# Zero sweep and seeds of a swept GRU on 16-bit operands, with both fp32 refills on ScalarE

**Profiler page.** How to read it: one execution, slowest core, us unless ns; L and a number is a source line. 1 busy time by engine, 2 the same in 40 slices (tenths; PEclk the granted TensorE clock), 3 DMA queues, 4 the chain that set the end, 5 groups by cost and what they waited for, 6 DMA issues and landing times.

```text
span 79.5 us, 1714 instructions; the slowest of 8 cores (76.5 to 79.5 us)
## 1 busy us (share of the span) xinstructions
PE 71.5 (90%) x488; PEld 60.6 (76%) x488; DVE 62.3 (78%) x254; ACT 52.7 (66%) x203; POOL 5.8 (7%) x12
## 2 busy tenths in 40 slices
PE   6869954899999999899999999999989999999950
PEld 6757833677887676699999999999977898766820
DVE  0015889887888899999999999999996369988620
ACT  0706563977777799999999999999950288170000
POOL 1004001000000000000000000000000991000000
PEclk9999999955555999999999999999999999999999
DMA  0950850000000000000000000000000000000022
GB/s 2 239 124 16 277 219 0 0 8 8 0 0 0 0 0 0 0 8 0 4 0 0 0 0 8 0 4 0 0 0 4 0 8 0 0 0 0 0 70 74
DMA packets 1343, 2.14 MB, mean 27 GB/s; under 512 B 412, under 2 KB 1204, under 8 KB 1332
## 3 DMA queue, kind: packets, MB, share of 16 engines
q1 hardware_dynamic: 900, 1.74, 6.9%
q10 hardware_dynamic: 432, 0.27, 1.3%
HBM read 1.74 MB, written 0.26 MB: 25 GB/s over the span
## 4 chain that ended last, share of the span: by engine, by line
PE 75%; DVE 10%; DMA 5%; issue 4%; ACT 2%; DVEq 0%
PE bank L283 49%; PE bank L397 9%; PE bank L310 6%; DMA w_in_sb<-w_in 5%; PE bank L454 5%; PE bank L448 3%; DVE reset_round L634 3%; DVE update L638 2%; DVE state_round L642 2%; PE bank L441 1%; PE bank L413 1%; ACT cand L556 1%; DVE in_low L809 1%; DVE x L647 1%; DVE out_sb L752 1%
## 5 line engine op out<-in xcount | busy, mean ns | idle before, releaser
L283 PE MATMUL bank<-in_high,ident_round 128*128 128x256 f32 x56 | 20.0, 402 | 2.0 <-DVE in_low L809 1.0
L283 PE MATMUL bank<-state_full,w_rec_sb 128*128 128x128 f32 x112 | 20.2, 303 | 0.2 <-DVE state_full L642 0.2
L556 ACT ACTIVATE cand<-bank 128x128 f32<-128x128 f32 x56 | 15.6, 279 | 6.0 <-PE bank L283 5.1
L638 DVE SCALAR_TENSOR_TENSOR update<-z_gate,cand 128x128 f32<-128x128 f32 x60 | 16.7, 279 | 2.5 <-ACT cand L556 1.3
L283 PEld LDWEIGHTS bank<-state_full,w_rec_sb 128*128 128x128 f32 x112 | 15.6, 189 | 1.1 <-ACT bank L564 0.3
L553 ACT ACTIVATE z_gate<-bank 128x128 f32<-128x128 f32 x56 | 15.7, 280 | 0.6
L283 PEld LDWEIGHTS bank<-in_high,ident_round 128*128 128x128 f32 x56 | 11.8, 234 | 2.5 <-DVE in_high L807 1.2
L642 DVE TENSOR_TENSOR_SCAN state_round<-z_gate,update 128x129 f16<-128x129 f32 x28 | 11.9, 424 | 0.1
L642 DVE TENSOR_TENSOR_SCAN state_full<-z_gate,update 128x129 f32<-128x129 f32 x28 | 11.8, 421 | 0.0
L283 PE MATMUL bank<-reset_full,w_rec_sb 128*128 128x128 f32 x56 | 10.9, 276 | 0.4 <-ACT cand L556 0.4
L283 PE MATMUL bank<-state_round,w_rec_round 128*128 128x128 f16 x56 | 9.8, 254 | 0.2
(11 more groups left out here) (82 smaller groups left out, 78.3 us busy)
## 6 DMA issues: line engine op xcount, KB each, us to landing
moe_w<-w_moe SPq DMA_DIRECT2D x1, 968.0 KB
x_sb<-x_t SPq DMA_DIRECT2D x2, 128.0 KB, 3.6
out_t<-out_sb SPq DMA_DIRECT2D x2, 128.0 KB, 2.7
w_in_sb<-w_in ACTq DMA_DIRECT2D x1, 192.0 KB, 3.8
w_rec_sb<-w_rec SPq DMA_DIRECT2D x1, 192.0 KB, 4.1
small_sb<-small ACTq DMA_DIRECT2D x1, 37.5 KB, 3.9
ident_bf<-identity ACTq DMA_DIRECT2D x1, 32.0 KB, 4.3
sel_sb<-selectors SPq DMA_DIRECT2D x1, 24.0 KB
```

Source lines behind the costliest of these rows:

```text
L283: return pe.matmul(dst, lhs, rhs, start=start, stop=stop, skip_group_check=True)
L556: return act.activation(row_tokens(cand, b, count), bank_of(H, b, count), ACT.Tanh)
L638: return dve.scalar_tensor_tensor(out=update[:, b:b + count, 1:SLOT], in0=z_gate[:, b:b + count, 1:SLOT], scalar=1.0, in1=by_row(row_token ...
```

**Timings so far.**

| what | value |
|---|---|
| span of the eight cores | 77.4, 78.4, 77.6, 78.4, 79.5, 77.1, 76.5, 79.3 us |
| granted clock of the eight cores, mean | 0.974, 0.997, 0.978, 0.993, 0.936, 0.956, 0.978, 0.957 |
| busy on core 4: PE, DVE, ACT | 71.5 (90%), 62.3 (78%), 52.7 (66%) us |
| granted clock of core 4 in forty slices of 2 us | full, but for slices 9 to 13 at 0.5 (about 16 to 26 us) |
| DVE busy, core 4, 30 to 50 us | 5.00 of 5, 5.00 of 5, 10.00 of 10 us |
| one gate or candidate on ACT, 128x128 | 279 ns; one item's three start at 26.73, 26.91, 27.07 us |
| f16 sweeps on core 4 | weighing of item 8 at 16.14, of item 20 at 26.51, of item 28 at 31.93 us |

**Task.**

```python
def step(H, xs):
    xz, xr, xh = xs                      # X @ Wx*.T + bx*, all steps at once
    Z = sigmoid(xz + H @ Whz.T + bhz)
    R = sigmoid(xr + H @ Whr.T + bhr)
    H_tilda = tanh(xh + R * H @ Whh.T + bhh)
    H_new = Z * H + (1.0 - Z) * H_tilda
    return H_new, H_new @ Whq.T + bhq
x = x + gru(x, cond)                     # 128 steps, 128 channels
x = x + moe(x, cond)                     # one shared expert, top 2 of 8 routed
```

**Change tried.** Sweep zero's products and every seed of an f16 sweep are made from f16 copies of x and the input weights; a second f16 matmul of a diagonal of biases with ones adds the bias. So one seed of 256 columns becomes two. Sweep zero on ScalarE goes by row in the first chunk. The exact inputs for the fp32 sweeps are made later, by fp32 matmuls between the items of the f16 sweeps, and the split of H moves from VectorE to ScalarE and TensorE. ScalarE refills both R and Z; VectorE refills nothing. Biases come with the input weights, GpSimd builds the identity, and the warm-up grows from 50 to 72 matmuls.

```diff
+KEEP_HIGH = {B + CB + b: b for b in range(B)}
+KEEP_REST = {2 * B + CB * c: c for c in range(CHUNKS)}
+KEEP_LOW = {item + B: b for item, b in KEEP_HIGH.items()}
+KEEP_EXACT = {3 * B + CB * (gate * B + b): (gate, b) for gate in (R, Z) for b in range(B)}
+WARM_UP, WARM_WAIT, WARM_TURN = 72, 6, 10
...
-            def seed(gate, c, full=False):
-                dst = gate_bank[gate][c]
-                add(dst, ident_round[:, :], tokens(in_high[:, gate, :], c), start=True)
-                if full:
-                    add(dst, ident_round[:, :], tokens(in_low, c))
+            def gate_cols(tensor, gate):
+                return tensor[:, gate * P:(gate + 1) * P]
+            def add_input(gate, c):
+                return add(gate_bank[gate][c], gate_cols(w_in_round, gate), tokens(x_round, c), start=True)
+            def add_bias(gate, c):
+                add(gate_bank[gate][c], gate_cols(bias_diagonal, gate), ones_round[:, :])
+            def seed(gate, c):
+                add_input(gate, c)
+                add_bias(gate, c)
+            def seed_exact_cand(c):
+                add(gate_bank[H][c], ident_round[:, :], tokens(in_high, c), start=True)
+                add(gate_bank[H][c], ident_round[:, :], tokens(in_low, c))
...
+            keep_warm(banks[6], WARM_UP)
+            pe.wait_ge(x_rounded, 1)
+            pe.wait_ge(w_in_z_rounded, 1)
+            add_input(Z, 0).then_inc(first_done, 1)
+            pe.wait_ge(w_in_h_rounded, 1)
+            add_input(H, 0).then_inc(first_done, 1)
+            pe.wait_ge(w_in_r_rounded, 1)
+            add_input(R, 0)
+            keep_warm(banks[6], WARM_WAIT)
+            pe.wait_ge(x_rounded, 2)
+            add_input(Z, 1).then_inc(first_done, 1)
+            add_input(H, 1).then_inc(first_done, 1)
+            add_input(R, 1)
+            def first_biases(c):
+                pe.wait_ge(z_done, (c + 1) * CB)
+                add_bias(Z, c)
+                pe.wait_ge(cand_done, (c + 1) * CB)
+                add_bias(H, c)
+            def exact_cand_input(c):
+                pe.matmul(cand_in[c][:, 0:CN], gate_cols(w_in_sb, H), tokens(x_sb, c), start=True, stop=True).then_inc(cand_in_done, 1)
+            def subtract_high(c):
+                pe.wait_ge(cand_high, (c + 1) * CB)
+                if c == 0:
+                    pe.wait_ge(ident_rounded, 2)
+                add(cand_in[c][:, 0:CN], ident_minus[:, :], tokens(in_high, c)).then_inc(cand_rest, 1)
+            def exact_gate_input(gate, b):
+                if b == 0:
+                    pe.wait_ge(cand_low, CB if gate == R else B)
+                pe.matmul(row_tokens(kept[gate], b), gate_cols(w_in_sb, gate), row_tokens(x_sb, b), start=True, stop=True).then_inc(kept_done, 1)
...
+            def seed_gate(gate, item):
                 if item + B >= FULL_ITEM:
                     return
-                if item >= B:
-                    pe.wait_ge(r_done, swept(item))
-                    pe.wait_ge(z_done, item + 1)
+                pe.wait_ge(r_done if gate == R else z_done, swept(item) if gate == R else item + 1)
+                seed(gate, chunk_of(item))
...
+                    if closes_chunk(item - 1) and item > B:
+                        seed_gate(R, item - 1)
+                    if closes_chunk(item - 2) and item > B + 1:
+                        seed_gate(Z, item - 2)
                     gate_of_item(Z, item)
-                if item == B:
-                    pe.wait_ge(r_high, 1)
-                    project(R, 1)
-                if closes_chunk(item - 2) and item - 2 >= CB:
-                    seeds_of_gates(item - 2)
-                if closes_chunk(item - 3):
-                    seed_of_cand(item - 3)
+                if closes_chunk(item - 3) and item > B + 2:
+                    seed_cand(item - 3, True)
                 if item > B:
                     cand_of_item(item - 1)
+                if closes_chunk(item - 2) and item > B + 2:
+                    seed_cand(item - 2, False)
+                if item == B:
+                    exact_cand_input(0)
+                if item == B + 1:
+                    first_biases(1)
+                if item == B + 2:
+                    exact_cand_input(1)
+                if item in KEEP_REST:
+                    subtract_high(KEEP_REST[item])
+                if item in KEEP_EXACT:
+                    exact_gate_input(*KEEP_EXACT[item])
...
-            def refill_r(item):
+            def refill(gate, item):
                 if closes_chunk(item) and next_full(item):
-                    act.wait_ge(r_done, swept(item))
+                    act.wait_ge(r_done if gate == R else z_done, swept(item) if gate == R else item + 1)
+                    if item < FULL_ITEM:
+                        act.wait_ge(kept_done, (gate + 1) * B)
                     c = chunk_of(item)
-                    act.activation(gate_bank[R][c], in_ps[R][c], ACT.Identity, bias=bias_of(R)).then_inc(r_seeded, 1)
+                    act.activation(gate_bank[gate][c], in_ps[gate][c], ACT.Identity, bias=bias_of(gate)).then_inc(r_seeded if gate == R else z_seeded, 1)
+            def keep_cand(b, dst, low):
+                if low:
+                    act.wait_ge(cand_rest, b // CB + 1)
+                else:
+                    act.wait_ge(cand_in_done, b // CB + 1)
+                act.activation(row_tokens(dst, b), row_tokens(cand_in[b // CB], b % CB), ACT.Identity, bias=bias_of(H)).then_inc(cand_low if low else cand_high, 1)
+            act.wait_ge(w_in_loaded, 16)
+            round_to(w_in_round[:, Z * P:H * P], w_in_sb[:, Z * P:H * P]).then_inc(w_in_z_rounded, 1)
+            round_to(w_in_round[:, H * P:], w_in_sb[:, H * P:GATES * P]).then_inc(w_in_h_rounded, 1)
+            act.wait_ge(bias_ready, 1)
+            for b in range(CB):
+                first_z(0, b, 1)
+                first_cand(0, b, 1)
+            first_z(1, CB, CB)
+            first_cand(1, CB, CB)
...
+                    refill(R, item - 2)
                     act.wait_ge(h_pre, swept(item - 2))
                     candidates((item - 2) % B).then_inc(cand_done, 1)
+                    refill(Z, item - 2)
...
+                    if item in KEEP_HIGH:
+                        keep_cand(KEEP_HIGH[item], in_high, False)
+                    if item in KEEP_LOW:
+                        keep_cand(KEEP_LOW[item], in_low, True)
                     act.wait_ge(z_pre, swept(item))
                     z_gates(item % B).then_inc(z_done, 1)
-                if item == B:
-                    round_r(1)
...
+            def round_x(c):
+                dve.wait_ge(x_loaded[c], 16)
+                dve.tensor_copy(tokens(x_round, c), tokens(x_sb, c)).then_inc(x_rounded, 1)
+            round_x(0)
+            dve.wait_ge(w_in_loaded, 16)
+            dve.tensor_tensor(bias_sum[:, :], w_in_sb[:, W_BIAS_IN:W_BIAS_REC], w_in_sb[:, W_BIAS_REC:W_IN_END],
+                              ALU.add).then_inc(bias_ready, 1)
+            round_x(1)
...
-            def round_z(c):
-                dve.wait_ge(z_done, (c + 1) * CB)
-                dve.tensor_scalar(tokens(in_high[:, Z, :], c), in_ps[Z][c], bias_of(Z), None, ALU.add).then_inc(z_high, 1)
-            def split_h(c):
-                dve.wait_ge(cand_done, (c + 1) * CB)
-                dve.tensor_scalar(tokens(in_high[:, H, :], c), in_ps[H][c], bias_of(H), None, ALU.add).then_inc(h_high, 1)
-                dve.wait_ge(h_high, c + 1)
-                dve.scalar_tensor_tensor(out=tokens(in_low, c), in0=in_ps[H][c], scalar=bias_of(H),
-                                         in1=tokens(in_high[:, H, :], c).bitcast(F32), op0=ALU.add, op1=ALU.subtract).then_inc(h_low, 1)
...
-                refill_z(item - 1)
...
+            pool.affine_select(ident_bf[:, :], ones[:, :], [[-1, P]], ALU.is_equal, 0.0, base=0, channel_multiplier=1).then_inc(ident_made, 1)
+            pool.wait_ge(ident_made, 1)
+            pool.tensor_scalar(ident_minus[:, :], ident_bf[:, :], -1.0, None, ALU.mult).then_inc(ident_rounded, 1)
+            pool.tensor_copy(ident_round[:, :], ident_bf[:, :]).then_inc(ident_rounded, 1)
+            pool.wait_ge(w_in_loaded, 16)
+            pool.tensor_copy(w_in_round[:, 0:Z * P], w_in_sb[:, 0:Z * P]).then_inc(w_in_r_rounded, 1)
+            pool.wait_ge(bias_ready, 1)
+            for gate in range(GATES):
+                pool.tensor_scalar(bias_diagonal[:, gate * P:(gate + 1) * P], ident_bf[:, :], bias_sum[:, gate:gate + 1], None, ALU.mult).then_inc(diagonal_ready, 1)
             pool.wait_ge(w_rec_loaded, 16)
-            pool.tensor_copy(w_rec_round[:, 0:H * P], w_rec_sb[:, 0:H * P]).then_inc(rounded, 1)
-            pool.tensor_copy(w_rec_round[:, H * P:], w_rec_sb[:, H * P:]).then_inc(rounded, 1)
+            pool.tensor_copy(w_rec_round[:, 0:Z * P], w_rec_sb[:, 0:Z * P]).then_inc(w_rec_r_rounded, 1)
...
+        "w_in": side_by_side(arr(L0_cond_Wxr).T, arr(L0_cond_Wxz).T, arr(L0_cond_Wxh).T,
```

(61 more changed lines are left out.)

42 lines of the change are left out of this document (11 added, 31 removed).

**Estimate beforehand.** VectorE was taken to bound both kinds of sweep, with ScalarE the limit in the fp32 sweeps after the change. Sum: 81.3 - 1.7 (fp32 sweeps) - 4.0 (start) + 0.4 (f16 sweeps) = 76.0 us, range 74.2 to 78.4.

**After the run.** Change in run time: -5.0%.

The changed kernel takes 77.27 us (median of 4 runs, 76.84 to 82.29) against 81.27 us (median of 4, 80.67 to 81.70). The ratio is 0.9495, with a 95% interval of 0.9409 to 0.9581: 5% faster.

The account below looks back on a forecast made before the run.

Parts of the forecast that it names:

- the fp32 sweeps: Moving the Z refill off VectorE in these sweeps saves 0.12 us a chunk, over 14 chunks 1.7 us.
- the clock: No term in the sum, only the range; halved through all seven f16 sweeps, with fp32 gain lost, near 84 us.
- the start: First weighing to item 8: fp32 products, stored inputs and splits stand ahead of items; removing them saves about 4 us.
- The first marks: With the changed start, the first weighing comes near 6 us and item 8 near 12.
- ScalarE's sum of 1.7 us a chunk: Fp32 sweeps: ScalarE becomes the limit, six activations about 0.17 us apart plus two refills of some 0.33 us.
- VectorE's 1.46 us: Fp32 sweeps: what VectorE needs a chunk without the 0.38 us Z refill, against 1.84 us before.
- The f16 sweeps: After the start they stay at VectorE's pace; double seeds and late exact products on TensorE add 0.4 us.
- the cost of the half clock: On core 4 before, 12 items took 0.86 us each instead of 0.68, so 2.2 us.

**Why the prediction held, and which term of it failed.**

The prediction was 76.0 us within 74.2 to 78.4; the time is 77.27 us. The direction and the main place were right; one term of the sum, the fp32 sweeps, was wrong by a factor of six, and a term that the sum did not have, the clock, made good most of it.

**Main cause: the start.** The prediction said that fp32 products, stored inputs and their splits stand ahead of the first items, and that about 4 us would go. The size was too large: by item 8, where the prediction put it, 3.3 us were gone on the median core (15.92 to 12.61) and 2.4 on the slowest. The weighing of item 12 (items are counted from 0 in the order in which VectorE weighs them; four make a sweep) moved from 19.28 to 15.66 us on the median core, 3.6 us of the 3.75 us by which item 59 moved. Put back step by step into the changed kernel, the pieces moved it to:

| put back, each on top of the one before | item 12, us | from item 0 to item 12, us | time, us |
|---|---|---|---|
| nothing | 15.66 | 9.59 | 77.27 |
| fp32 products of sweep zero | 16.96 | 10.08 | 77.31 |
| six VectorE operations of 256 columns, as many as once stored and split the inputs | 17.60 | 10.57 | 78.10 |
| VectorE's old order: resets of sweep one ahead of the last weighings of sweep zero | 17.84 | 11.10 | 78.55 |
| TensorE's waits for those operations | 19.02 | 11.70 | 79.49 |
| (the kernel before) | 19.28 | 12.39 | 81.27 |

Item 12 by itself contains when the first item came in that execution, which differs by some tenths for causes outside these pieces, so the steps are read from the middle column. Fp32 products make the first weighing later (6.88 us instead of 6.02) and add 0.5 us behind it; VectorE's work adds 0.5, its order 0.5, and TensorE's waits for what VectorE stored 0.6. Together that is 2.1 of the 2.8 us behind the first weighing. The other 0.7 us were not isolated. They lie ahead of item 4: on cores 1 and 3 of the kernel before, item 4 comes 6.1 us after item 0, with all four pieces put back 5.1. On its cores 5 and 6 it is 5.2, and what parts these from 1 and 3 is the rate of the first fp32 products: the activations that follow them start 0.4 us apart on 5 and 6, and 0.8 us on 1 and 3. So the likely rest is fp32 products at this low rate behind the old, shorter warm-up, which no run put back together; the stores of R on ScalarE, put back by none either, are the rival. The table's steps depend on their order, since the VectorE operations alone cost 1.2 us.

The waits were not a term of their own in the prediction. They are an in-order effect: a seed of the second chunk waited for a stored input, 0.97 and 1.09 us in the trace of before, and the candidate products of the first chunk, whose operands were there at 10.36 and 11.60 us, stood behind it until 11.87 and 13.49. Seeds from f16 x, weights and biases need only what is cast by 7.7 us, even on the slowest core.

On the products, the Trainium skill, "FP8 and Floating Point Precision", TensorE Precision Notes, says that true fp32 goes through the array in four passes. The changed kernel's trace agrees: in the expert stage 12 fp32 products of 256 columns take 5.43 us, 0.45 us each, while f16 products of 256 columns start 0.11 us apart, a quarter.

**The first marks.** The first weighing was put near 6 us, and comes at 6.02 on the median core. Item 8 was put near 12 us and comes at 12.61, and at 13.73 on the slowest core, where x is there only at 5.09 us and the weights at 5.29.

**The fp32 sweeps: the failed term.** The prediction took 0.12 us a chunk from moving the Z refill off VectorE, 1.7 us in all. Measured are 0.28 us from item 28 to 59 (28.88 to 28.60), and 0.31 us by putting the refill back on VectorE. The step that failed is ScalarE's sum of 1.7 us a chunk (two refills of 0.33 us and six activations 0.17 apart). A refill occupies 0.36 to 0.37 us (42.26 to 42.63 us), and the trace of before had already shown 0.35 (41.10 to 41.45); the six activations are 0.15 to 0.22 us apart, 0.18 on average. So the chunk is 1.79 us, and 0.05 us a chunk is gained, where 1.84 less 1.7 would have been 0.14. One chunk of the stretch, items 38 to 40, takes 1.97 us; with the six VectorE operations added to the start it takes 1.80 and the stretch 28.46, although the code there is the same, so 0.15 us of the missing gain has another cause, which is open. With ScalarE's Z refill left out the stretch takes 26.72 us, which shows that this refill holds the pace; and the chunk then stops at 1.66 us, so VectorE's 1.46 us was out of reach as well. The refill was moved from an engine that was full to one that it filled.

The Trainium skill, "ScalarE: Activation LUTs", Rules for kernel authors, advises VectorE for plain additions. Here the stretch is 0.3 us shorter with the refill on ScalarE, since VectorE has the scans; the measurement decides. It is no more than that: with the refill back on VectorE the kernel took 76.65 us against 77.27, so the time shows no gain.

**The f16 sweeps.** 0.4 us was added for double seeds and late exact products. At the full clock item 12 to 28 went from 10.80 to 10.95 us, so the term measured 0.15 us. Items 8 to 12 take 3.05 us where four at pace take 2.7, but they took 3.25 before on the two cores whose clock stayed full. The added matmuls mostly fit beside the rest: TensorE is busy 1.88 to 1.93 of each 2 us between 20 and 30 us before (core 1), and 2.00 between 18 and 26 us after (core 5).

**The clock.** The prediction left it to the range. On the slowest core of before, items 12 to 28 took 12.20 us with half-clock slices, where the other cores took 10.8: 1.4 us that are in no term of the sum. (The prediction put the cost of the half clock at 2.2 us for items 8 to 20, against VectorE's pace; against the cores whose clock stayed full it is 1.7 us.) The two cores of before whose clock stayed full span 78.4 us, 1.1 us less than that slowest core. So about 1.1 us of the 4.0 measured is the clock, an estimate, and it made good most of the missing 1.4 us of fp32 gain. Had the cores fallen as before, the time would be near 78.4 us, the upper end of the range. That the number came out within 1.3 us is luck to this extent. Ahead of its fall TensorE on that core was busy little, by stretches of 2 us (the busy times are of PE, PEld, DVE, ACT and POOL, then come the granted clock, the DMA share and GB/s):

```profile
10.00:12.00 2.00, 1.03 (x9) 0.69 (x8) 1.74 (x7) 1.15 (x5) 0.00 (x0) 1.00 0.48 198
12.00:14.00 2.00, 0.97 (x10) 0.74 (x9) 1.79 (x6) 0.85 (x5) 0.24 (x1) 1.00 0.00 0
14.00:16.00 2.00, 1.68 (x15) 1.31 (x13) 1.86 (x9) 1.85 (x11) 0.00 (x0) 0.91 0.00 0
16.00:18.00 2.00, 2.00 (x12) 1.54 (x11) 1.66 (x7) 1.42 (x9) 0.00 (x0) 0.50 0.04 8
```

But core 3 of the same execution had as little to do, and its clock stayed full, here and in all stretches up to 60 us:

```profile
10.00:12.00 2.00, 1.03 (x10) 0.71 (x8) 1.79 (x7) 1.09 (x5) 0.24 (x1) 1.00 0.09 32
12.00:14.00 2.00, 0.91 (x10) 0.69 (x7) 1.79 (x6) 0.85 (x5) 0.00 (x0) 1.00 0.00 0
```

On the slowest core of the changed kernel TensorE is busy 1.88 to 2.00 us of each such stretch from 6 to 26 us, and the clock stays full:

```profile
10.00:12.00 2.00, 2.00 (x19) 1.44 (x17) 1.73 (x7) 1.90 (x12) 0.00 (x0) 1.00 0.62 245
12.00:14.00 2.00, 1.88 (x19) 1.27 (x18) 1.90 (x9) 2.00 (x12) 0.32 (x1) 1.00 0.00 0
```

With fp32 products, VectorE's work and order and TensorE's waits all put back, one core of eight fell again, from 0.78 us busy in the stretch ahead to a clock of 0.56. With the shorter warm-up alone two cores fell for about 3 us, without a measurable change of the time. So thin work on TensorE is what the traces show ahead of each half clock, but it did not always bring one, and six VectorE operations added alone left TensorE with 0.51 to 0.93 of 2 us on seven cores without a fall. The longer warm-up is a small part where the products are f16; with fp32 products no run has the short one. How much each holds stays open, since which cores fall changes from execution to execution. The Trainium skill, "TensorE: Matmul & The Clock Gate", HAM oscillation, tells of a kernel with waits for DMA between bursts of matmuls, in which each next burst started at the lower clock. The rows of the slowest core agree, with waits for VectorE in place of DMA; those of core 3 do not.

**What to carry to other kernels.**

In this kernel a product on TensorE that waits for what another engine stores holds the products behind it, ready or not: here TensorE stood idle for 0.97 and 1.09 us with a ready product behind. Recomputing the input in f16 at 0.11 us a product can be cheaper than storing it once, when the store stands in the pipeline's fill.

To compare starts of different executions, count from the first item and not from the start of the span: here the first item came 0.46 us apart in two kernels that do not differ ahead of it.

Before work is moved off the full engine, sum the distances between the starts on the one that gets it, and ask also what the pace would be with the work gone altogether: here 1.66 us a chunk was the floor, and 1.79 what the receiver allowed.

A start that keeps TensorE busy can be worth more than its own microseconds, where a thin one is followed by a stretch at 1.2 GHz, as on six of the eight cores before.

**What was not expected of the hardware.**

- Fp32 products of sweep zero ran at half their later rate, as at the lower of the two levels, while the profile shows a granted clock of 1.00. In the kernel before, the first activations on core 3, which follow them one by one, start at 5.59, 6.42 and 7.21 us, some 0.8 us apart, and later products of the same size take 0.45 us. Five of the eight cores show this, and there TensorE had been idle for 0.67 to 1.09 us ahead of the first product. On two others (cores 5 and 6, idle for 0.44 and 0.47 us) the activations are 0.4 us apart, at the same granted clock of 1.00. For the first 8 us the distances say more than the strip.
- A 256-column refill on ScalarE lasts 0.45 us and occupies 0.36 to 0.37, while a 128-column activation lasts 0.28 and occupies 0.15 to 0.22. Twice the columns cost about twice the engine's time; the durations suggest less.
- Three operations of 128 columns on GpSimd that make the diagonals of biases took 2.03 us on the slowest core of the changed kernel, 0.68 us each, where its casts of the same size took 0.28 to 0.45. They stand ahead of the recurrent weights' casts, whose first began at 7.59 us.
